# Attention scores made twice from 32-row sets in place of stacked scores and transposed probabilities

## What was changed

Four heads of 32 form one set, so a batch has four steps instead of 16. The scores of a head are three matmuls on that head's own 32 partitions of q and k (high by high, high by low, low by high), straight from the projections' results; the four heads of a set lie on four sets of partitions and write four PSUM banks. VectorE takes the negated maxima of all four, they are split, transposed by TensorE (`mx`, `mxT`), and the scores are then made a second time with keys on the partitions, and a fourth matmul adds the negated maximum. The exponential of these is already what the product with v needs. The sums over keys come from GpSimd's additions of the two key tiles (`pairs`) and matmuls with ones; their inverses are ScalarE's exp(-ln) with one Newton step on VectorE. The stack copies, the transposes of probabilities and their copies are gone. High halves of `xT` and `cT` are now copied by ScalarE. The sum with the residual is kept in a tile of its own (`xr`), and its load and store are issued by SyncE.

The diff is cut to the scores and the softmax:

```diff
-        q_stack = sh.over("q_stack", 4 * two, [P, H, T], F32R)
-        k_stack = sh.over("k_stack", 5 * two, [P, H, T], F32R)
-        qk = sh.over("qk", 6 * two, [P, 4, HB, T])
+        qk = sh.over("qk", 4 * two, [P, 4, KC, T], F32R)
+        raw_qk = sh.over("raw_qk", 4 * two, [P, 2, KC, D])
...
-            def exps(b, s):
-                t = H * b + s
-                after(act, maxed, t + 1)
-                after(act, turned, t - 1)
-                if s % 8 == 0:
-                    after(act, rsum, 2 * b + s // 8 - 1)
-                for q in range(TT):
-                    last = nc.scalar.activation(pr[:, s % 2, q, :], S[s % 2][:, T * q:T * q + T], ACT.Exp,
-                                                bias=negmax[:, s % 2, q:q + 1],
-                                                accum_out=den[:, s // 8, s % 8, q:q + 1])
-                last.then_inc(expd, 1)
...
-            def spread(b, jp):
-
-                after(pe, rden_out, 2 * b + jp + 1)
-                for j in range(2):
-                    for q in range(TT):
-                        last = turn(M[:, T * j + P * q:T * j + P * q + P],
-                                    rden[:, q, 4 * j:4 * j + 4, :].rearrange("p h d -> p (h d)"), ident[:])
-                last.then_inc(rden_mm, 1)
...
-                            last = mm(S[s % 2][:, T * qt:T * qt + T], q_stack[:, s, P * qt:P * qt + P], k_stack[:, s, :],
-                                      start=True, stop=True)
-                        last.then_inc(score, 1)
...
-                        for kt in range(TT):
-                            for qt in range(TT):
-                                last = turn(TP[hh % 2][:, T * kt + P * qt:T * kt + P * qt + P],
-                                            pr[:, hh % 2, qt, P * kt:P * kt + P], ident[:])
-                        last.then_inc(turned, 1)
...
+                        for a in range(EX):
+                            after(pool, expd, EX * (HB * b + s) + a + 1)
+                            after(pool, pv, HB * b + s)
+                            nc.gpsimd.tensor_tensor(pairs[:, 2 * a:2 * a + 2, :], pT[:, 2 * a:2 * a + 2, 0, :],
+                                                    pT[:, 2 * a:2 * a + 2, 1, :], ALU.add).then_inc(paired, 1)
...
+                        n = HB * bb + ss
+                        after(act, pv, n + 1)
+                        nc.scalar.activation(lnden[:], O[:, T:2 * T], ACT.Ln).then_inc(den_ln, 1)
+                        after(act, den_ln, n + 1)
+                        after(act, den_inv, n)
+                        nc.scalar.activation(guess[:], lnden[:], ACT.Exp, scale=-1.0).then_inc(den_guess, 1)
...
+            def take_max(n):
+                by_tile = mx[:].rearrange("p q (c j) -> p c q j", c=HB)
+                after(dve, score, n + 1)
+                nc.vector.reduce_max(rawmax[:], S[:].rearrange("p c (q t) -> p c q t", q=TT), axis=AX.X,
+                                     negate=True).then_inc(maxed, 1)
+                after(dve, maxed, n + 1)
+                after(dve, max_mm, n)
+                nc.vector.tensor_copy(by_tile[:, :, :, 0].bitcast(F32R), rawmax[:]).then_inc(max_hi, 1)
+                after(dve, max_hi, n + 1)
+                nc.vector.tensor_tensor(by_tile[:, :, :, 1].bitcast(F32R), rawmax[:], by_tile[:, :, :, 0],
+                                        ALU.subtract).then_inc(max_lo, 1)
+
+            def normalise(n, par):
+                after(dve, den_guess, n + 1)
+                nc.vector.tensor_tensor(close[:], O[:, T:2 * T], guess[:], ALU.mult).then_inc(den_close, 1)
+                after(dve, den_close, n + 1)
+                nc.vector.scalar_tensor_tensor(inverse[:], close[:], 2.0, guess[:], ALU.subtract,
+                                               ALU.mult).then_inc(den_inv, 1)
+                after(dve, den_inv, n + 1)
+                after(dve, o_lo, n - 1)
+                nc.vector.scalar_tensor_tensor(o_n[:, par, :], O[:, 0:T], -1.0, inverse[:], ALU.mult,
+                                               ALU.mult).then_inc(o_norm, 1)
...
+            def scores(n, s):
+                for qt in range(TT):
+                    for i, (hq, hk) in enumerate(HALVES):
+                        for c in range(HB):
+                            r = slice(32 * c, 32 * c + 32)
+                            last = mm(S[:, c, T * qt:T * qt + T], qk[r, hq, s, P * qt:P * qt + P],
+                                      qk[r, 2 + hk, s, :], start=(i == 0), stop=(i == 2),
+                                      skip_group_check=True)
+                last.then_inc(score, 1)
+
+            def turned_scores(n, s):
+                after(pe, max_out, n + 1)
+                for kt in range(TT):
+                    for i, (hk, hq) in enumerate(HALVES):
+                        for c in range(HB):
+                            r = slice(32 * c, 32 * c + 32)
+                            mm(S[:, c, T * kt:T * kt + T], qk[r, 2 + hk, s, P * kt:P * kt + P],
+                               qk[r, hq, s, :], start=(i == 0), stop=False, skip_group_check=True)
+                    for c in range(HB):
+                        r = slice(32 * c, 32 * c + 32)
+                        last = mm(S[:, c, T * kt:T * kt + T], ones_r[r, :], mxT[r, :], start=False, stop=True,
+                                  skip_group_check=True)
+                last.then_inc(turned, 1)
+
+            def weigh(n, s, par):
+                after(pe, expd, EX * (n + 1))
+                after(pe, o_norm, n)
+                for kt in range(TT):
+                    for c in range(HB):
+                        mm(O[32 * c:32 * c + 32, 0:T], v[:, par, kt, DK * (HB * s + c):DK * (HB * s + c) + DK],
+                           pT[:, c, kt, :], start=(kt == 0), stop=(kt == TT - 1), skip_group_check=True)
+                for c in range(HB):
+                    after(pe, paired, EX * n + c // 2 + 1)
+                    last = mm(O[32 * c:32 * c + 32, T:2 * T], ones_wide[:, 0:DK], pairs[:, c, :], start=True, stop=True,
+                              skip_group_check=True)
+                last.then_inc(pv, 1)
...
-                        after(pe, expd, H * b + s - 1)
+                        after(pe, qk_lo, n + 1)
+                        after(pe, expd, EX * n)
+                        scores(n, s)
...
+                    if s == 0 and attn:
+                        after(pe, v_out, 2 * b + 1)
+                        project_v(b, 1, k % 2)
...
+                    if attn:
+                        after(pe, max_lo, n + 1)
                         for qt in range(TT):
...
+                            last = turn(S[:, 0, P * qt:P * qt + P], mx[:, qt, :], ident[:])
+                        last.then_inc(max_mm, 1)
...
+                        weigh(HB * bb + ss, ss, (k if s >= 1 else k - 1) % 2)
...
+                    if attn:
+                        turned_scores(n, s)
+
+                    if s == 0 and prep:
+                        if attn:
+                            after(pe, qk_lo, HB * (b + 1))
+                        project_qk(b + 1, 0, A[1], (k + 1) % 2)
```

More of the change, by code:

```diff
@@ L214, in attention_and_routing @@
         weights = [w_q, w_k, w_v, w_o]
[L216 to L223, removed]
         ORDER = (3, 0, 1, 2)
@@ L252, in _ @@
                 for i, bias in enumerate((bq, bk)):
[L253 to L256, removed]
+                    pool.dma_start(bqk[:, i, :], bias.rearrange("(c p) -> p c", p=P),
+                                   allow_slow_non_contiguous=True).then_inc(bqk_in, 16)
                 pool.memset(fold[:], 0.0).then_inc(const, 1)
@@ L270, in _ @@
                     for k in range(KC):
-                        for src, dst in pieces(i, k):
-                            last = act.activation(dst[0], src, ACT.Copy, scale=SCALE if i == 0 else 1.0)
-                        last.then_inc(split_hi, 1)
+                        act.activation(weights[i][:, 0, k, :], raw[i][:, k, :], ACT.Copy,
+                                       scale=SCALE if i == 0 else 1.0).then_inc(split_hi, 1)
                 act.wait_ge(setup_a, 1)
@@ L288, in _ @@
                         dve.wait_ge(split_hi, KC * n + k + 1)
[L289 to L293, removed]
+                        dve.scalar_tensor_tensor(weights[i][:, 1, k, :], raw[i][:, k, :], SCALE if i == 0 else 1.0,
+                                                 weights[i][:, 0, k, :], ALU.mult, ALU.subtract).then_inc(split_lo, 1)
+                dve.wait_ge(bqk_in, 32)
                 dve.tensor_scalar(bqk[:, 2, :], bqk[:, 0, :], SCALE, None, ALU.mult).then_inc(setup_v, 1)
@@ L336, in attention_and_routing, with stages, routes, before @@
         N_RDVE = 5
-        passed, passed_pool = sem("passed"), sem("passed_pool")
+        EX = 2
+        passed, passed_pool, passed_sp = sem("passed"), sem("passed_pool"), sem("passed_sp")
         block = st.enter_context(nc.Block())
+        def stages(b):
```

(172 more changed lines are left out.)

536 lines of the change are left out of this document (209 added, 327 removed).

## What the kernel has to compute

```python
def split_heads(x):
    return x.reshape(B, T, H, dk).transpose(0, 2, 1, 3)
qh = split_heads(q @ Wq + bq)          # q = layernorm(x), k = v = ctx_1024
kh = split_heads(k @ Wk + bk)
vh = split_heads(v @ Wv + bv)
scores = jnp.einsum('bhqd,bhkd->bhqk', qh, kh) / jnp.sqrt(jnp.float32(dk))
attn = jax.nn.softmax(scores, axis=-1)
ctx = jnp.einsum('bhqk,bhkd->bhqd', attn, vh)
...
x = x + jnp.tanh(g_xattn[0]) * (ctx @ Wo + bo)
x = x + jnp.tanh(g_ffn[0]) * ffn(layernorm(x))
```

## Where the time went without the edit

| | |
|---|---|
| median of three runs | 2256.88 us (2255.49 to 2258.36) |
| profiled execution, span | 2251.1 us |
| TensorE matmul busy | 1960.7 us (87%), 13886 instructions |
| TensorE weight load busy | 1347.7 us (60%) |
| VectorE busy | 1243.8 us (55%) |
| ScalarE busy | 971.1 us (43%) |
| GpSimd busy | 160.1 us (7%) |

### One profiled run, no edit

How to read it: one execution, slowest core, us unless ns; L and a number is a source line. 1 busy time by engine, 2 the same in 40 slices (tenths; PEclk the granted TensorE clock), 3 DMA queues, 4 the chain that set the end, 5 groups by cost and what they waited for, 6 DMA issues and landing times. The chain is left out here.

```text
span 2251.1 us, 41843 instructions
## 1 busy us (share of the span) xinstructions
PE 1960.7 (87%) x13886; PEld 1347.7 (60%) x13886; DVE 1243.8 (55%) x2501; ACT 971.1 (43%) x3127; POOL 160.1 (7%) x196
## 2 busy tenths in 40 slices
PE   5999999999999999999999999977766776767676
PEld 4888878888888888788877888742111111111122
DVE  5778777877787778777877887651000000000134
ACT  3666666666566666665666666641000000000000
POOL 1001010010010001001101001000000000000000
PEclk8999999999999999999999999988888788888889
DMA  5565656565556456556556556769999999999979
GB/s 162 140 151 148 144 132 155 138 156 123 149 150 152 122 143 156 142 125 146 153 136 152 123 144 146 205 235 380 422 422 422 422 423 422 422 423 422 401 253 385
DMA packets 138012, 520.34 MB, mean 231 GB/s; under 512 B 26333, under 2 KB 27357, under 8 KB 104894
## 3 DMA queue, kind: packets, MB, share of 16 engines
q1 hardware_dynamic: 117270, 460.82, 63.4%
q0 software_dynamic: 11840, 40.25, 5.5%
q10 hardware_dynamic: 8704, 16.78, 1.9%
HBM read 344.99 MB, written 38.40 MB: 170 GB/s over the span
## 5 line engine op out<-in xcount | busy, mean ns | idle before, releaser
L469 ACT ACTIVATE pr<-S,negmax 128x256 f32<-128x256 f32 x1024 | 476.7, 472 | 505.5 <-DVE negmax L645 441.5
L645 DVE TENSOR_REDUCE negmax<-S 128x2 f32<-128x512 f32 x512 | 350.7, 685 | 200.2 <-PE S L777 199.2
L787 PE MATMUL TP<-ident,pr 128*128 128x128 f32 x2048 | 307.4, 273 | 0.2
L787 PEld LDWEIGHTS TP<-ident,pr 128*128 128x128 f32 x2048 | 236.6, 140 | 1.5 <-issue 1.5
L1043 PE MATMUL OP<-ring,hT 128*32 128x512 f32 x1024 | 169.8, 823 | 74.2 <-DMA ring<-L_ffn_w_in 70.1
L738 PE MATMUL A<-xT,w_q 128*128 128x256 f32 x1536 | 218.6, 292 | 6.6 <-issue 5.1
L777 PE MATMUL S<-k_stack,q_stack 128*128 128x256 f32 x1024 | 210.7, 287 | 10.0 <-issue 5.5
L1026 PE MATMUL HP<-ring,m 128*32 128x512 f32 x1024 | 160.5, 777 | 66.6 <-DMA w2b<-L_ffn_w_in 65.3
L738 PE MATMUL A<-cT,w_k 128*128 128x256 f32 x1536 | 215.8, 290 | 2.8 <-DVE cT L598 2.8
L747 PE MATMUL A<-w_o,oT 128*128 128x512 f32 x768 | 209.5, 408 | 0.6 <-DVE oT L636 0.6
L747 PE MATMUL A<-w_v,cT 128*128 128x512 f32 x768 | 209.0, 408 | 0.0
(11 more groups left out here) (115 smaller groups left out, 2234.0 us busy)
## 6 DMA issues: line engine op xcount, KB each, us to landing
ring<-L_ffn_w_in SPq DMA_DIRECT2D x256, 1024.0 KB, 25.9
q_stack<-qk SPq DMA_DIRECT2D x512, 128.0 KB, 2.4
k_stack<-qk SPq DMA_DIRECT2D x512, 128.0 KB, 2.3
xt<-x_in SPq DMA_DIRECT2D x32, 512.0 KB, 3.6
ct<-ctx_in SPq DMA_DIRECT2D x32, 512.0 KB, 3.8
x<-x_in POOLq DMA_DIRECT2D x32, 512.0 KB, 5.2
y_out<-x POOLq DMA_DIRECT2D x32, 512.0 KB, 3.2
xr<-y_out SPq DMA_DIRECT2D x32, 512.0 KB, 12.4
```

The costliest lines, as they stand in the source:

```text
L469: last = nc.scalar.activation(pr[:, s % 2, q, :], S[s % 2][:, T * q:T * q + T], ACT.Exp, bias=negmax[:, s % 2, q:q + 1], accum_out=den[:, ...
L645: nc.vector.reduce_max(negmax[:, s % 2, :], S[s % 2][:, :].rearrange("p (q t) -> p q t", q=TT), axis=AX.X, negate=True).then_inc(maxed, 1)
L787: last = turn(TP[hh % 2][:, T * kt + P * qt:T * kt + P * qt + P], pr[:, hh % 2, qt, P * kt:P * kt + P], ident[:])
```

## Expected

TensorE's work per batch was taken as the bound: 17.3 us removed, maxima, denominators and 32-row scores added, 2 us for waits; 44.4 to likeliest 41 us, 3.6 less times 32, about 115 us saved: 2142 us, range 2060 to 2290.

## On the chip

New time over old: 1.0971, so slower.

The changed kernel takes 2474.85 us (median; 2472.68 to 2476.42), where the kernel before, run beside it, takes 2256.18. The ratio is 1.0971, with a 95% interval of 1.0955 to 1.0986: 9.7% slower, some 219 us.

The account below looks back on a forecast made before the run.

Parts of the forecast that it names:

- in both waits TensorE has a projection to do ... so little shows: I add 2 us a batch.: Quarter batch's 9.5 us chain: waits for maximum and exponentials lie under TensorE projections of 3.4 us; 2 us a batch added.
- TensorE loses 17.3 us of work a batch: Removed per batch: 64 probability transposes (9.6 us), 32 stacked score matmuls (6.5), 8 denominator transposes (1.2).
- busy time by count: TensorE's price per matmul, busy sum by count: 150 ns a transpose, 204 ns a stacked score matmul.
- the price of the 32-row matmuls: 224 score matmuls a batch, called the unknown: 8 us at 35 ns each if four run side by side, 12 at 55.
- The other side that was named: 32-row weight loads don't overlap, about 125 ns each: 28 us, batch 57, kernel about 2650 us; chance of slower 0.28.
- forecast at 1.1 us: Added TensorE work per batch for denominators: 16 narrow matmuls at 68 ns, 1.1 us.
- The forecast that TensorE needs 36 to 41 us a batch: TensorE's work per batch after removals and additions, in a batch 44.4 us long before.
- the copies that stacked q and k: Stack copies were hidden already, so removing them gives nothing.

## Afterwards

### Why the prediction was wrong

**Main cause.** The kernel became 219 us slower because TensorE, the engine that sets the time, stands idle about 4.3 us in the last quarter of nearly every batch (below, the stand) and then runs at half clock. It waits for the low half of the second `xT` tile, which VectorE's program order puts behind the maximum of that quarter, and that maximum in turn waits for scores. With that one instruction moved ahead of the maximum the kernel took 2318.56 us in place of 2474.85: 156 us of the loss came back. In the loop over the batches 95 us of this were idle time and 59 us came with the clock (1386.4 us of busy time against 1445.8 for the same matmuls, at a mean granted clock of 0.99 in place of 0.94). With the idle place filled with useless matmuls the clock there stayed at full, and the changed kernel got 57 us faster although it did more. The Trainium skill, in "TensorE: Matmul & The Clock Gate", Part 1, says that idle time lets the gate fall to half rate and that activity releases it; the trace agrees: a window behind the stand shows 0.50, and those there show 1.00 once the place is filled.

**The step that failed first: "in both waits TensorE has a projection to do ... so little shows: I add 2 us a batch."** The two waits are those for the maxima and for the exponentials, in each quarter of a batch. The step compared the length of a wait with the length of a projection, and for the maximum the two fit, as foreseen: TensorE waited for the maxima themselves only 24.8 us in the whole loop. But the step left out what else stands in the two queues. In that quarter TensorE has a group of transposes ahead of its projection, and VectorE has what frees their PSUM bank behind the maximum. Idle time was 195.9 us over 32 batches, 6.1 us a batch, where the prediction allowed 2 and nothing for the clock. Without the large stand it was still 3.2 us a batch, against 1.0 in the kernel before.

**The step that would have failed anyway: TensorE loses 17.3 us of work a batch.** This was taken from busy time by count: 150 ns for a transpose, 204 for a stacked score matmul. The sentence above that busy time by count is what one matmul costs the engine does not hold: matmuls of neighbouring groups overlap at their ends, and each group's busy time counts the shared stretch again. With the transposes of probabilities made twice, the kernel before took 187 us more, 91 ns each and not 150. From start to start a head's two scores and four transposes take 0.60 us where a projection follows and up to 0.85 us ahead of other groups. The sixteen of a batch add up to 10.7 us, and with the transposes of denominators to 11.4, not 17.3. The Trainium skill, in "Perfetto Trace Analysis", section "Identifying the Most-Contended Engine", warns that matmul busy time is not a good measure of how close TensorE is to its peak, because its instructions are pipelined. In this trace it misled about a price: 1.01 us by count against 0.60 from start to start.

**What was right: the price of the 32-row matmuls.** The prediction put the 224 of a batch at 8 us if four run side by side, and at 12 if they do so less well. In the trace of the changed kernel the first pass (the scores for the maxima, 24 matmuls a set of four heads) takes 0.92 us from start to start and the second (32 matmuls) 1.14, together 8.2 us a batch. With the first pass made twice an additional one costs 27 ns of TensorE. The other side that was named, weight loads one after another at 125 ns each, did not come about. The Trainium skill, in "TensorEngine Tiling (Array Packing)", section "Tiling Modes", says that different tiles can load weights and multiply in parallel; the trace agrees, 36 ns of busy time for a load that lasts 183 ns.

**The sum with what was measured.** With the stand gone and the clock back at 0.99, TensorE is busy 1386.4 us in the loop, 43.3 us a batch; before it was 1395.6, 43.6 us a batch. The change thus gave and took nearly the same work. By the starts in the timeline, 11.4 us of stacked scores and transposes went and 8.2 us of 32-row matmuls came, and with them 1.4 us of transposed maxima (0.31 to 0.39 us a set) and 2.2 us of matmuls for the denominators (0.55 us a set). The latter were forecast at 1.1 us, since 16 a batch were priced at 68 ns; but a float32 matmul of the program stands as two in the trace (240 in 7.5 batches, 32 a batch), so each costs twice that. The routing logits got 0.7 us cheaper (1.84 to 0.57, and 0.55 for a matmul that folds their parts). That is 12.1 us less and 11.8 us more, as the busy times say. The forecast that TensorE needs 36 to 41 us a batch rested on the 17.3. So even with perfect order there was next to nothing to win on the bounding engine: with the low half ahead of the maximum and the projection of v put ahead of the waiting transposes the kernel took 2297.66 us, still 1.6% over the one before, with 72.6 us of idle time in the loop against 30.7.

**Relief in the wrong place.** VectorE's busy time in the loop fell by 134 us (1105 to 971), ScalarE's by 168 (904 to 736), and the DMA engines' busy share from 0.58 to 0.15. None of them was the engine that sets the length of a batch; of the copies that stacked q and k the prediction had said so.

**Left open.** Which part of the remaining 37 us is due to the single set of score banks, and which to the order of the small waits (for the normalised x and the logits), was not tried.

### What to carry to other kernels

Price a group of matmuls from start to start of its neighbours in the timeline, or by making it twice, and not by a group's busy time over its count; here the removed work was 17.3 us a batch by the count and 11.4 by the starts, and a rebuild was paid for with work that wasn't there. When a chain over several engines is fitted under other work, write down for each wait what stands ahead of its release in the releasing engine's own order, not only how long the release takes. And read the granted clock behind an idle stretch of TensorE: here each stand of 4.3 us cost, on the mean, about 2 us more.

### What the runs showed of the hardware

With the first pass of scores made twice, an additional 32-row matmul of 256 columns (float32r) cost TensorE 27 ns when four sets of rows alternate, where a 128-row one takes 128 ns from start to start (12 in 1.53 us).

The matmuls of the logits (four in the program, eight in the trace), which wrote one set of 32 columns before the change and alternate over four sets after it, went from 1.84 to 0.57 us from start to start. Both are seen in the timelines of PE, first of the kernel before:

```profile
995.74 1.91 PE L862 MATMUL M<-x2T,gwT 128*32 128x256 f32 x8
997.58 0.72 PE L747 MATMUL A<-w_v,cT 128*128 128x512 f32 x2
```

then of the kernel after:

```profile
1000.01 0.64 PE L798 MATMUL M<-x2T,gwT 128*32 128x256 f32 x8
1000.58 0.44 PE L805 MATMUL S<-ident,mx 128*128 128x128 f32 x2
```

Only what went to different sets of columns came out as if it ran side by side. The four products of the old form also added up in one place, and whether that or the shared columns kept them apart was not separated.
